# Causal mask of the diagonal squares: half by spare operand rows, the two triangles by two 64-column products

### What is the reference?

```python
qkv = jnp.einsum('bsm,qhdm->qbhsd', x, W_qkv)
Q, K, V = (qkv[0], qkv[1], qkv[2])
scale = 1.0 / np.sqrt(dk)
scores = jnp.einsum('bhqd,bhkd->bhqk', Q, K)
causal_mask = jnp.triu(jnp.ones((S, S), dtype=bool), k=1)
scores = jnp.where(causal_mask, NEG_INF, scores) * scale
attn = jax.nn.softmax(scores, axis=-1)
ctx = jnp.einsum('bhqk,bhkd->bhqd', attn, V)
```

### Which lines change?

Six rows per head are spare in both operands. Four of them now hold, for each of the four 128-wide tiles of the sequence, a step: -1e30 on the query side for the first 64 positions of the tile, 1 on the key side for its last 64. Their product is -1e30 for queries of the first half against keys of the second half of the same tile, and 0 elsewhere, so this quarter of every diagonal square is masked in the score product itself. The two remaining triangles (queries and keys both in the first half, or both in the second) are masked by two products of 64 weight columns and 4 x 64 = 256 moving columns, placed at column 0 and column 64 of the array. The step rows of the plain operands arrive with the loads that exist; those of the padded operands (KPAD, QPAD) are loaded once, by eight transfers of 16 KB on GpSimd's queue at the start of the stage, and TensorE waits for them ahead of its first score.

```diff
+MH_ROW, ML_ROW, STEP_ROW = 3 * DK, 3 * DK + 1, 3 * DK + 2
+HALF_TILE = P // 2
...
                     @block.gpsimd
                     def _(pool):
+                        pool.wait_ge(rows_in, 64)
+                        pool.wait_ge(keys_zeroed, 1)
+                        for j in range(GH):
+                            row = j * QR + STEP_ROW
+                            pool.dma_start(KPAD[row:row + TPB, :, j, :].bitcast(F32),
+                                           QK[KW, 0, 0, STEP_ROW:STEP_ROW + TPB, :].unsqueeze(1).broadcast_to([TPB, 2, S])).then_inc(steps_in, 16)
+                        pool.wait_ge(queries_zeroed, 1)
+                        for j in range(GH):
+                            row = j * QR + STEP_ROW
+                            pool.dma_start(QPAD[row:row + TPB, :, j, :].bitcast(F32),
+                                           QK[QW, 0, 0, STEP_ROW:STEP_ROW + TPB, :].unsqueeze(1).broadcast_to([TPB, 2, S])).then_inc(steps_in, 16)
                         ln.finish(pool, nc.gpsimd, 1, 1)
...
+                        def mask_halves(bank, which):
+                            by_head = bank.rearrange("p (j k) -> p j k", j=GH)
+                            for h in range(2):
+                                part = slice(h * HALF_TILE, (h + 1) * HALF_TILE)
+                                last = nc.tensor.matmul(by_head[part, :, part], MASK[:, EYE, part],
+                                                        MASK[:, which:which + GH, part], start=False, stop=True,
+                                                        tile_position=(0, h * HALF_TILE))
+                            return last
...
                             if qt == kb:
-                                last = nc.tensor.matmul(bank, MASK[:, EYE, :], MASK[:, QMASK:QMASK + GH, :],
-                                                        start=False, stop=True)
+                                last = mask_halves(bank, QMASK)
...
                             if qt == kb:
-                                last = nc.tensor.matmul(scoret[u % 2][:], MASK[:, EYE, :], MASK[:, KMASK:KMASK + GH, :],
-                                                        start=False, stop=True)
+                                last = mask_halves(scoret[u % 2][:], KMASK)
...
                         pe.wait_ge(mask_ready, 1)
+                        pe.wait_ge(steps_in, 16 * 2 * GH)
                         pe.wait_ge(qk_first, 96)
...
+    at = np.arange(S)
+    for t in range(TPB):
+        middle = t * P + HALF_TILE
+        head_rows[0, 2 + t] = np.where((at >= t * P) & (at < middle), NEG, 0)
+        head_rows[1, 2 + t] = (at >= middle) & (at < (t + 1) * P)
```

More of the change, by code:

```diff
@@ L44 @@
 QR = P // GH
-MH_ROW, ML_ROW = 3 * DK, 3 * DK + 1
+MH_ROW, ML_ROW, STEP_ROW = 3 * DK, 3 * DK + 1, 3 * DK + 2
+HALF_TILE = P // 2
 NEG = -1e30
@@ L1208, in gated_attention_gated @@
                          "chain_c", "pads_set", "xn2_ready", "turned2", "z2_ready", "k_done", "r_done", "k_relu", "ka_ready",
-                         "r_ready", "vk_done", "gated", "x2_done", "stored", "old_ready", "mix_ready",
+                         "r_ready", "vk_done", "gated", "x2_done", "stored", "old_ready", "mix_ready", "steps_in",
                          "fw_in", "w0_ready", "chain_0", "xn0_ready", "turned0", "z0_ready", "k0_done", "r0_done", "k0_relu",
@@ L1216, in gated_attention_gated @@
                  chain_c, pads_set, xn2_ready, turned2, z2_ready, k_done, r_done, k_relu, ka_ready,
-                 r_ready, vk_done, gated, x2_done, stored, old_ready, mix_ready,
+                 r_ready, vk_done, gated, x2_done, stored, old_ready, mix_ready, steps_in,
                  fw_in, w0_ready, chain_0, xn0_ready, turned0, z0_ready, k0_done, r0_done, k0_relu,
```

### What did one profiled run look like?

The page is one execution under the profiler, slowest core; times in us unless marked ns, Lnnn a source line. Parts: engine busy times, 40 slices in busy tenths (PEclk is TensorE's granted clock), DMA queues, the critical chain, the costliest instruction groups (busy, mean ns, idle before and its releaser), DMA issues. The chain is left out here.

```text
span 1182.1 us, 20492 instructions
## 1 busy us (share of the span) xinstructions
PE 981.8 (83%) x6636; PEld 733.8 (62%) x6636; DVE 685.5 (58%) x1514; ACT 716.5 (61%) x1294; POOL 447.9 (38%) x950
## 2 busy tenths in 40 slices
PE   4469999992777762899999736899999999999998
PEld 4369999981334441899999723455555555555556
DVE  7954333332789858343333247776777666767626
ACT  2257777752678860777777453466657566565675
POOL 0057777772133210777777601131331313121012
PEclk9999999995889965799999958999999999999999
DMA  9312211123011000112212242535253342424202
GB/s 294 109 37 53 52 53 52 52 51 98 20 28 54 18 28 1 48 50 52 53 53 52 47 143 92 145 99 151 68 148 100 104 120 81 133 80 139 66 18 72
DMA packets 83095, 92.02 MB, mean 78 GB/s; under 512 B 20336, under 2 KB 53744, under 8 KB 82928
## 3 DMA queue, kind: packets, MB, share of 16 engines
q1 hardware_dynamic: 71928, 68.39, 19.7%
q0 software_dynamic: 9984, 20.47, 6.8%
q10 hardware_dynamic: 1080, 1.87, 0.5%
HBM read 61.05 MB, written 30.67 MB: 78 GB/s over the span
## 5 line engine op out<-in xcount | busy, mean ns | idle before, releaser
L1612 ACT ACTIVATE a_PT<-a_scoret 128x512 f32<-128x512 f32 x320 | 185.5, 602 | 154.8 <-PE a_scoret L1796 117.5
L596 DVE TENSOR_TENSOR m_H<-m_up,m_G 128x512 f32<-128x512 f32 x156 | 107.9, 691 | 204.3 <-PE m_up L702 140.9
L577 POOL DMA_INDIRECT m_XB<-xs_scratch,m_TOKEN x156 | 152.1, 975 | 156.7 <-POOLq L340 109.8
L1398 DVE TENSOR_REDUCE a_RAW<-a_score 128x4 f32<-128x1024 f32 x128 | 154.9, 1215 | 95.1 <-PE a_score L1786 63.1
L565 POOL DMA_INDIRECT ys_scratch<-m_Y,m_PLACE x156 | 154.7, 992 | 53.7 <-issue 45.4
L1796 PE MATMUL a_scoret<-a_QPAD,a_K 128*128 128x512 f32 x320 | 150.7, 472 | 4.5 <-ACT a_PT L1612 2.7
L1783 PE MATMUL a_score<-a_KPAD,a_Q 128*128 128x512 f32 x320 | 147.2, 466 | 8.1 <-DMA a_KPAD<-qk_scratch 5.6
L719 PE MATMUL m_yp<-W,m_H 128*128 x1248 | 152.2, 275 | 1.9 <-DVE m_H L596 1.9
L719 PEld LDWEIGHTS m_yp<-W,m_H 128*128 128x128 f32 x1248 | 146.3, 192 | 2.2 <-issue 2.2
L194 POOL TENSOR_TENSOR a_ln_m<-a_ln_ST 128x4 f32<-128x4 f32 x20 | 4.4, 222 | 353.7 <-DVE a_ln_ST L163 353.7
L661 ACT ACTIVATE m_WC<-WHI 128x1024 fp32r x78 | 82.7, 1061 | 33.2 <-PE m_up L702 32.3
(11 more groups left out here) (357 smaller groups left out, 2102.4 us busy)
## 6 DMA issues: line engine op xcount, KB each, us to landing
c_GB<-ys_scratch SPq DMA_DIRECT2D x32, 256.0 KB, 3.4
a_Q<-qk_scratch SPq DMA_DIRECT2D x32, 256.0 KB
a_K<-qk_scratch SPq DMA_DIRECT2D x31, 256.0 KB
qk_scratch<-a_HI SPq DMA_DIRECT2D x28, 256.0 KB, 3.4
a_KPAD<-qk_scratch SPq DMA_DIRECT2D x126, 48.0 KB
a_QPAD<-qk_scratch SPq DMA_DIRECT2D x124, 48.0 KB
WLO<-in_w_dram SPq DMA_DIRECT2D x2, 2048.0 KB, 13.0
qk_scratch<-a_LO SPq DMA_DIRECT2D x14, 256.0 KB, 3.7
```

The costliest lines, as they stand in the source:

```text
L577: nc.gpsimd.indirect_dma_start(XB[:, i % IN, t, :], None, XS, bass.IndirectOffsetOnAxis(ap=TOKEN[:, at:at + 1], axis=0)).then_inc(rows_in[ ...
L596: nc.vector.tensor_tensor(H[:, i % 2, half, :], up[half][:], G[:, half, :], ALU.mult).then_inc(h_ready, 1)
L1398: nc.vector.tensor_reduce(out.rearrange("p o j -> p (o j)"), read, axis=AX.XY, op=ALU.max).then_inc(max_done, 1)
L1612: nc.scalar.activation(PT[:, s % 2, u, :], scoret[u % 2][:], ACT.Exp, scale=SCALE).then_inc(exp_done, 1)
```

### What were the times without the change?

| | |
|---|---|
| median of three runs | 1183.42 us |
| the profiled execution: its time, its span | 1183.95 us, 1182.1 us |
| TensorE (PE) busy over the span | 981.8 us (83%) |
| VectorE (DVE) busy | 685.5 us (58%) |
| ScalarE (ACT) busy | 716.5 us (61%) |
| GpSimd (POOL) busy | 447.9 us (38%) |
| mask products of `unit_score` and `unit_scoret` | 128 and 128 in the program |

### Faster or slower?

Run time went up by 1.7%.

The changed kernel takes 1206.06 us (median of four runs, 1201.55 to 1209.26) against 1183.26 us before (median of four as well): the ratio is 1.0173, with a 95% interval of 1.0139 to 1.0206. It is slower by 20 us by this ratio and by 23 us by the two medians, where 12 us faster was forecast.

What follows compares the result with a forecast made beforehand. TensorE was taken to set the pace of the attention steps. Cheaper masks remove 20 us of its work, 7 us of that is lost in waits, so 13 us is gained: 1171 us, range 1158 to 1184 us.

Steps and rivals of the forecast that it cites:

- What bounds the kernel: Attention steps, 890 to 990 us: TensorE sets the pace, busy 95.26 us of 100; VectorE 70.56, ScalarE 63.36.
- A mask costs 0.23 us before: TensorE's 512-column mask products: a pass costs about 0.23 us; 256 of them take 59 us in all.
- The halves run side by side: Two 256-column mask products were to overlap in their strips, as the weighting products do in 32-column strips.
- A pair costs 0.15 us, so that 0.08 us is saved 256 times: Mask pairs on TensorE: 0.15 us each, not 0.12, because of a weight load; 20 us of work removed.
- A third of the work saved is lost in waits for the readers: Attention steps: ScalarE and VectorE become the limit in places, so 7 of 20 us is lost to waits.
- The transfers and the rows are free: Eight new transfers cost nothing at the end, GpSimd being idle 42.77 us; extra product rows are free.
- The way to the other side: Mask pairs don't overlap, second weight load not hidden: 0.28 us a pair, 13 us, 1196 us; slower by over 0.5%: 0.10.

### Why was the prediction wrong?

**The main cause.** The kernel got slower (1206.06 us against 1183.26) because a mask in two 64-column strips costs TensorE 0.43 us where the whole-array mask cost 0.23. The array goes from whole to strips and back around every one of the 256 masks, at a fixed price of about 0.33 us. With the columns of both products cut from 256 to 4, a mask still took 0.33 us, and the kernel was still slower than before (ratio 1.0067, 1.0041 to 1.0092). With two 256-column products on the whole array the price vanished (0.24 us a mask, ratio 1.0004, 0.9981 to 1.0028). With the same strip products grouped so that the array changes half as often, the loss fell from 1.0173 to 1.0057.

**What bounds the kernel: right.** TensorE was said to set the pace of the attention steps. It did before (95 us busy of 100 in the steady steps), and still more after (98).

**A mask costs 0.23 us before: right.** Two masks with a product between them stand 0.46 us apart, and two 256-column halves on the whole array took 0.24 us.

**The halves run side by side: right.** With the second product of each pair cut from 256 to 4 columns the kernel took 1205.35 us, against 1206.06 with both whole, so the second one's columns cost nothing.

**A pair costs 0.15 us, so that 0.08 us is saved 256 times: wrong, and this is the step that failed.** A pair cost 0.43 us, so 0.20 us was added 256 times, 51 us of TensorE work instead of 20 us less. The term put at nothing, without a reason, was the price of going into strips and back: 0.32 to 0.33 us a pair. The prediction read the side-by-side gain from the weighting products. Those go into 32-column strips once a step and stay there for 16 products, so that the way in and out is spread thin: in the trace before, the last score product stood 0.32 us ahead of them (995.96 to 996.28) instead of 0.23, and the first product behind them began together with its weight load, which was not done ahead:

```profile
995.96 0.40 PE L1783 MATMUL a_score<-a_KPAD,a_Q 128*128 128x512 f32 x1
...
998.57 0.19 PEld L1796 LDWEIGHTS a_scoret<-a_QPAD,a_K 128*128 128x128 f32 x1 [0.20 <-issue]
998.57 0.50 PE L1796 MATMUL a_scoret<-a_QPAD,a_K 128*128 128x512 f32 x1
```

The pairs pay such a price for each two products. The 0.15 us was near for a pair that finds the array in strips: with pairs put right behind one another, a second pair cost 0.11 us. The Trainium skill, "TensorEngine Tiling (Array Packing)", Key Properties, states that changing the tiling mode, and not just the tile, drains the engine. The runs agree that the change of mode costs time (0.33 us in and out with 4 columns a product) and a change of strip does not to speak of (a second pair, which changes the strip twice more, cost 0.11 us with its 256 columns). That the cost is a drain, no run shows.

**A third of the work saved is lost in waits for the readers: waits for ScalarE and VectorE did absorb TensorE work, but here it was work added.** Eight masks a step at 0.20 us more are 1.6 us of added TensorE work, and a step grew by only 0.68 us. Part of the rest went into time that TensorE had spent waiting: its idle time was 14.35 us of the 300 from 790 to 1090 us before and 3.97 us after. Of a step that is 4.8% of 12.29 us before and 1.3% of 12.96 us after, 0.4 us less waiting. The other half of the 0.9 us may have been waits hidden by the modelled lengths of records (0.39 us for a product that costs 0.23). That last half is inferred, not shown.

The slack also shows in the prices. A mask dearer by 0.10 us cost 0.7% of the kernel, one dearer by 0.20 us cost 1.6% to 1.7%.

**The transfers and the rows are free: right.** With the rows and transfers kept and the mask again one 512-column product, the kernel took 1185.41 us against 1185.86 us for the kernel before.

**The way to the other side.** Its mechanism was that the pairs do not overlap and that a second weight load is exposed, with 0.28 us a pair and 1196 us. Slower was the right side, but for another reason: the pairs overlap, and a second weight load on the whole array cost 0.01 us. What was missing is a price of changing the division itself.

### What carries over to other kernels?

Column strips pay when many products follow one another in them, as the 16 weighting products of a step did (5,120 columns in 2.36 us). Count the changes between whole array and strips, and charge each way in and out together about 0.3 us, the price measured here, more than a whole 512-column bf16 product (0.23 us). If strip products must stand between whole-array ones, put them next to one another, as far as their readers can wait. Read the cost of a product from the distance between starts of its neighbours: here the records of the masks became shorter while the masks became dearer.

### What did the runs show of the hardware?

- A pair of products in two 64-column strips between whole-array products cost 0.33 us with 4 moving columns in each product, and 0.43 us with 256, the way in and back included. A second pair without a change between them cost 0.11 us.
- A weight load for a whole-array product could start with the mask ahead of it when that mask was on the whole array too (both at 746.30 us in the kernel before). Behind a strip pair it started only with its own product, 0.23 us after the pair's start. Whether the array must be empty first or the loads can't run ahead for another reason was not told apart.
- Four spare rows of the contraction, filled with numbers as large as 1e30, changed nothing in the kernel's time (ratio 0.9998, 0.9979 to 1.0018).
